# Context in 128 rows, two early loads on ScalarE's queue, query and key projected pair by pair

**Profile.** One profiled execution on the slowest core, in us unless ns is written; L12 is line 12 of the kernel. 1 busy time (PEld: TensorE's weight loads), 2 busy tenths in 40 slices (PEclk: granted clock), 3 DMA queues, 4 the chain that ended last, 5 costly groups with the idle time before them and its releaser, 6 DMA issues.

```text
span 236.4 us, 3613 instructions; the slowest of 8 cores (233.4 to 236.4 us)
## 1 busy us (share of the span) xinstructions
PE 218.4 (92%) x1449; PEld 194.0 (82%) x1449; DVE 100.2 (42%) x257; ACT 90.4 (38%) x217; POOL 18.2 (8%) x22
## 2 busy tenths in 40 slices
PE   7269999896999998999989999999989999999994
PEld 7169577784599988999869899999879789999883
DVE  2045999768241314785645252557343100000000
ACT  3021879333332355100340265676347233323230
POOL 6000016127000000000050000000000000000000
PEclk9858999998899999999999799999999999999999
DMA  6999998508020466345983047800043297889300
GB/s 115 256 401 287 312 360 297 204 7 265 1 90 3 180 227 216 133 177 177 291 281 144 0 172 211 328 1 3 0 164 97 97 340 226 298 295 308 137 0 19
DMA packets 7281, 42.09 MB, mean 178 GB/s; under 512 B 925, under 2 KB 1525, under 8 KB 2914
## 3 DMA queue, kind: packets, MB, share of 16 engines
q1 hardware_dynamic: 7266, 41.88, 52.6%
HBM read 41.76 MB, written 0.11 MB: 177 GB/s over the span
## 4 chain that ended last, share of the span: by engine, by line
PE 77%; DVE 12%; DMA 5%; POOL 2%; ACT 2%; issue 1%; SPq 1%; DVEq 0%
PE bank L171 67%; DMA ring<-w_qk 5%; DVE kz L507 2%; PE bank L1035 2%; DVE xn L454 2%; PE bank L780 2%; POOL prob L227 2%; PE bank L752 1%; DVE prob L519 1%; DVE cT L500 1%; DVE split_lo L477 1%; PE bank L173 1%; PE bank L174 1%; PE bank L175 1%; DVE mx L518 1%
## 5 line engine op out<-in xcount | busy, mean ns | idle before, releaser
L171 PE MATMUL bank<-xT,ring 128*128 128x112 f32 x592 | 71.7, 281 | 7.1 <-DMA ring<-w_qk 6.6
L171 PEld LDWEIGHTS bank<-xT,ring 128*128 128x128 f32 x592 | 70.6, 198 | 8.8 <-DMA ring<-w_qk 6.1
L171 PE MATMUL bank<-ring,hT 128*112 128x256 f32 x196 | 44.5, 379 | 0.0
L171 PEld LDWEIGHTS bank<-ring,hT 128*112 128x112 f32 x196 | 33.7, 177 | 6.6
L433 ACT ACTIVATE hT<-bank,cb_sb 128x112 f32<-128x112 f32 x64 | 17.2, 361 | 30.1 <-PE bank L171 30.0
L737 DVE SCALAR_TENSOR_TENSOR X<-bank,share,X 112x256 f32<-112x256 f32 x8 | 3.9, 484 | 49.6 <-PE bank L171 49.6
L780 PE MATMUL bank<-ident 128*128 128x128 f32 x92 | 15.1, 329 | 1.6 <-POOL ident L218 1.6
L780 PEld LDWEIGHTS bank<-ident 128*128 128x128 f32 x92 | 14.3, 239 | 1.8 <-POOL ident L218 1.6
L688 DVE CUSTOM_DVE_ANT_0 p<-bank,mask_sb 112x375 f32<-112x375 f32 x16 | 8.7, 548 | 8.7 <-PE bank L171 8.6
L171 PE MATMUL bank<-v,p1T 125*112 125x64 f32 x96 | 11.7, 258 | 0.0
L173 PE MATMUL bank<-split_hi,cTs_hi 128*125 128x512 f32 x24 | 11.1, 463 | 0.6 <-DVE split_lo L477 0.6
(11 more groups left out here) (189 smaller groups left out, 281.2 us busy)
## 6 DMA issues: line engine op xcount, KB each, us to landing
ring<-w_e SPq DMA_DIRECT2D x16, 1024.0 KB, 6.3
ring<-w_gu SPq DMA_DIRECT2D x4, 1024.0 KB, 6.4
ring<-w_f SPq DMA_DIRECT2D x3, 1024.0 KB, 6.1
ring<-w_wq SPq DMA_DIRECT2D x2, 1024.0 KB, 10.7
ring<-w_w SPq DMA_DIRECT2D x2, 1024.0 KB, 13.0
ring<-w_dn SPq DMA_DIRECT2D x4, 512.0 KB, 4.7
ring<-w_qk SPq DMA_DIRECT2D x2, 512.0 KB, 8.4
ring<-w_qk SPq DMA_DIRECT2D x1, 1024.0 KB, 13.4
```

The lines of the kernel that those rows point to most:

```text
L171: return nc.tensor.matmul(o, left, right, start=start, stop=stop)
```

**Old kernel.**

- time, median of 3: 239.72 us (238.85 to 240.01)
- profiled execution, span of the slowest core: 236.4 us
- spans of the 8 cores: 233.4 to 236.4 us
- mean granted clock of TensorE: 0.964 (slowest core)
- TensorE busy: 218.4 us (92%)
- VectorE, ScalarE, GpSimd busy: 42%, 38%, 8%
- read from HBM: 41.76 MB, 177 GB/s over the span
- TensorE waiting for `ring<-w_qk`, 0 to 75 us: 6.6 us, longest 5.9 us
- VectorE waiting for `ctx_sb<-ctx`: 8.1 us, once

**Reference program.**

```python
xn  = layernorm(x)                                   # 112 x 256
qkv = xn @ W_qkv + b_qkv                             # 256 x 3072: q, k, v of 16 heads of 64
k   = k + pos_enc
x   = x + softmax(q @ k.T / 8) @ v @ W_out + b_out
cn  = layernorm(ctx, ln1_g, ln1_b)                   # 375 x 256
ck, cv = cn @ wk, cn @ wv                            # 375 x 1024 each
x   = x + l2norm(layernorm(x) @ wq) @ (l2norm(ck).T @ cv) @ wo + bo
# then an MLP, a mixture of 16 + 2 experts, and layer 1 (attention, cross attention with MLP, 8 experts)
```

**Change tried.** The context is padded on the host to 128 rows (384 KB), and the compute instructions still read 125 of them. The loads of `ca` (80 KB of biases and gains) and of the context leave SyncE's queue, where they stood between `qk0` and `qk1`, and become the first two instructions of ScalarE. `rows` (571 KB) is loaded behind the chunk `ao` and no longer ahead of it. TensorE projects pair by pair, queries and then keys of a pair; the queries' semaphore is raised at the last pair.

```diff
-    x_in, ctx_in, mask_in = dram("x", [T, D]), dram("ctx", [CP, CH, D]), dram("mask", [T, S2])
+    x_in, ctx_in, mask_in = dram("x", [T, D]), dram("ctx", [P, CH, D]), dram("mask", [T, S2])
...
-            ctx, cT0 = esb("ctx_sb", [CP, CH, D]), esb("cT0", [P, KT, S2])
+            ctx, cT0 = esb("ctx_sb", [P, CH, D]), esb("cT0", [P, KT, S2])
...
                 for name, cols in CHUNKS:
-                    if name == "qk1":
-                        sp.dma_start(ca[:, :], ca_in).then_inc(s("ca_loaded"), 16)
-                        sp.dma_start(ctx[:, :, :], ctx_in).then_inc(s("ctx_loaded"), 16)
-                    if name == "ao":
+                    if name == "wq":
                         sp.dma_start(rows[:, :], rows_in.partition_broadcast(T)).then_inc(s("rows_loaded"), 16)
-                    if name == "wq":
                         sp.dma_start(cb[:, :], cb_in).then_inc(s("cb_loaded"), 16)
...
             @block.scalar
             def _(act):
+                act.dma_start(ca[:, :], ca_in).then_inc(s("ca_loaded"), 16)
+                act.dma_start(ctx[:, :, :], ctx_in).then_inc(s("ctx_loaded"), 16)
...
-                    V.tensor_scalar(ctx[:, m], ctx[:, m], cmv[:, m, 0:1], cstd[:, m:m + 1], ALU.subtract, ALU.mult).then_inc(s("c_norm"), 1)
+                    V.tensor_scalar(ctx[0:CP, m], ctx[0:CP, m], cmv[:, m, 0:1], cstd[:, m:m + 1], ALU.subtract, ALU.mult).then_inc(s("c_norm"), 1)
...
-                for half in range(2):
-                    for hp in range(4):
+                for hp in range(4):
+                    for half in range(2):
                         ins = qk(half, f"qk{hp // 2}", (hp % 2) * 512 + half * 2 * P, hp)
-                    ins.then_inc(s("a_qk"), 1)
+                        if hp == 3:
+                            ins.then_inc(s("a_qk"), 1)
```

More of the change, by code:

```diff
@@ L484, in _ @@
                 for m in range(CH):
-                    ins = V.bn_stats(cstats[:, m], ctx[:, m])
+                    ins = V.bn_stats(cstats[:, m], ctx[0:CP, m])
                 c.link(ins)
@@ L800, in _ @@
                     for m in range(CH):
-                        ins = nc.tensor.transpose(ps[4 + k][:, m * CP:(m + 1) * CP], ctx[:, m, tile(k)], ident[0:CP, 0:CP])
+                        ins = nc.tensor.transpose(ps[4 + k][:, m * CP:(m + 1) * CP], ctx[0:CP, m, tile(k)], ident[0:CP, 0:CP])
                     ins.then_inc(s("c_turned"), 1)
@@ L1177 @@
     shared = {n: np.ascontiguousarray(a) for n, a in shared.items()}
-    each = [dict(shared, x=np.ascontiguousarray(i["x"][b]), ctx=np.ascontiguousarray(i["ctx_1024"][b].reshape(CH, CP, D).transpose(1, 0, 2)),
+    each = [dict(shared, x=np.ascontiguousarray(i["x"][b]), ctx=np.pad(i["ctx_1024"][b].reshape(CH, CP, D).transpose(1, 0, 2), ((0, P - CP), (0, 0), (0, 0))),
                  mask=np.ascontiguousarray(i["mask_BxSxS2_ff0"][b])) for b in range(NCORES)]
```

**Effect.** The kernel now needs 1.5% less time.

The changed kernel took 236.55 us (median of 4, 235.17 to 236.71), the kernel before 239.36 us beside it (median of 4, 238.85 to 240.01). The ratio is 0.9852, 95% interval 0.9826 to 0.9877: faster by 1.5%, or about 3.5 us of 239.7, where 7.3 us had been forecast. The two medians by themselves lie only 2.8 us apart (ratio 0.988), so with 4 executions each the gain is known no better than 2.8 to 3.5 us. The time lies at the upper edge of the range (236.5). In some executions the cores of one die show a lower clock and a longer span; the ratios leave these out, and of the profiles only that of the kernel with the gap filled is of such an execution, by 1%. The profiled execution's slowest core spans 234.7 us in place of 236.4 us, the median of the 8 cores 232.2 in place of 235.1 us.

What follows compares the result with a forecast made beforehand. Bound by the arrival of the first loads: VectorE's long run starts at 12.4 in place of 20.1 us, gaining 7.7 (about 5 landing, about 3 clock and order), less 0.4 for small waits; 239.7 becomes 232.4 us, range 230.0 to 236.5.

Steps and rivals of the forecast that it cites:

- The loads of the early stretch: First loads: context lands at about 8 us in place of 12.78, `qk1` near 9 in place of 13.9.
- `qk0` lands up to 1 us later: First chunk of query and key weights: lands up to 1 us later than before, as it shares the engines.
- 16 matmuls on `qk0`, 16 on `qk1`, mostly at full clock: First projection on TensorE: ends near 11.9 us; with 0.5 for three transposes VectorE starts L500 near 12.4.
- clock and order: First projection on TensorE: about 3 us of the 7.7 us gain at VectorE's start, beside about 5 from earlier landing.
- `wk` and `wv` had slack: Loads needed behind the early stretch: come some 3 us earlier and keep up; 0.4 us taken off for small waits.
- the later stages shift as a whole: Later stages, held to be bound by TensorE: move as a whole, in a forecast gain of 7.3 us.
- The strongest way to the other side: Early loads: two queues divide one rate, `x` and `qk0` 2 us later, clock falls, about 241.5 us; slower 0.03.

Runs made afterwards that it cites:

- the kernel with the gap filled: The changed kernel with 7 dummy matmul calls in place of 2 between the transposes of x and the first projection; ratio 0.983 to the kernel before.

**Why the prediction was right in direction and twice too large.**

**What made the kernel faster.** The main cause is the layout of the context with 128 rows. Alone it makes the kernel 1.0% faster (ratio 0.990, 0.987 to 0.993), because the context is read at 8.9 us in place of 12.1 and TensorE gets the weights behind it in the queue 2.5 us earlier, at 10.7 in place of 13.2 us (medians of 8 cores; against the old loads on the same chip 2.7 and 2.0 us). Projecting pair by pair alone gives 0.3% (0.997, 0.995 to 0.999), moving the two loads to ScalarE's queue alone nothing (0.999, 0.997 to 1.001), and the whole change without that move gives all of it (0.984, against 0.984 with it on the same chip). The Trainium skill, page "DMA: Bandwidth & Descriptors", section "Why a DMA increments its semaphore by 16 and not by 1", says that a copy uses the largest number of DMA engines up to 16 that divides its rows, so 5 for 125 rows and 16 for 128. The traces agree: with 125 rows five context packets are in flight most of the time, with 128 rows up to 15 to 19, and the kernel before moved 256 GB/s with the context in flight and 410 GB/s behind it. The packets' records do not name the engine that carried each.

**The loads of the early stretch: right in kind.** The prediction said that TensorE is bound by its first loads, that the 125 rows hold up what follows them, and that the context would land near 8 us and `qk1` (the second chunk of query and key weights) near 9. In the changed kernel the context was read at 8.5 us (median), the last packet of `qk1` landed at 9.7 us (9.2 to 10.8), and TensorE never waited for `qk1` by itself. One reading was loose: before the change TensorE did not stand still until `qk1` came at 13.9 us, it did 8 matmuls from 6.85 us and then waited 5.9 us.

**"`qk0` lands up to 1 us later": missed.** The first chunk of weights, `qk0`, releases the first projection. On the slowest core this started at 9.13 us in place of 6.85, 2.3 us later, and 1.6 us later between the medians (8.4 for 6.8). The move of two loads to ScalarE's queue did it: with that move alone the projection started at 8.6 us, with the whole change but that move at 7.1. The Trainium skill, page "DMA: Bandwidth & Descriptors", section "Issuing engines are not separate DMA queues", says that the DMAs of different issuing engines run on the same 16 DMA engines and interleave; these starts agree.

**"16 matmuls on `qk0`, 16 on `qk1`, mostly at full clock": the step that failed.** The prediction counted on TensorE's full clock through the 32 matmuls of the first projection, so that VectorE's long run of work would start at 12.4 us; clock and order were worth about 3 us of a forecast gain of 7.7 at that point. TensorE was idle for 1.2 to 2.9 us before `qk0`, and on 6 of 8 cores the 32 matmuls ran slow for a part: they took 5.35 to 6.79 us, and 3.80 and 3.94 on the other two (the granted clock on the slowest core was 0.50 from 10 to 12 us). On the slowest core VectorE's run started at 16.40 us, 3.7 us earlier than before and not 7.7; on the two fast ones at 12.6 and 12.8, as forecast; on the median core at 14.4. Dummy matmuls put into the gap show the cause: with them the 32 took 3.80 to 4.07 us on all cores and the run started at 13.0 us (median), in place of 14.9 on the same chip.

**"`wk` and `wv` had slack", "the later stages shift as a whole": missed too, and this is why mending the clock brought no time.** `wk` and `wv` hold the weights for the context's keys and values, which ScalarE and then VectorE split. The prediction had `wk` come some 3 us earlier than before; its landing moved from 22.1 to 19.7 us (medians), and with the dummy matmuls it was 20.9 (20.2 without them on the same chip). Two kernels had VectorE's run start at 13 us: the one with the dummy matmuls, and the changed kernel with its two loads back on SyncE's queue. In both ScalarE waits 2.3 to 4.2 us for `wk`, VectorE waits for ScalarE on 14 of the 16 cores, and the stage from VectorE's run to the next LayerNorm of x takes 33.7 to 33.9 us in place of 32.7. Another 1.0 to 1.3 us goes behind that LayerNorm, where the clock falls on more of their cores (5 of 8 against 2) while TensorE waits for the normalised x; why on more was not tested. Their ratios are 0.983 and 0.984, that of the changed kernel 0.984. So a start at 13.0 or 12.8 us gave no more than one at 14.9, and nothing suggests that the forecast start at 12.4 us would have given 7.3 us.

**A loss not foreseen.** In the first profile every core had stretches at a granted clock of 0.81, and the part behind the first stages took 185.1 us in place of 183.4. In later runs, probably on another chip, the same kernel had none and 182.0 us there. Its ratio to the kernel before was 0.984, against 0.985 in the first runs, or 0.988 by their medians, so the stretches cost between nothing and about 1 us. They are not the main part of the shortfall, as without them the gain was 3.8 us where 7.3 us had been forecast.

**The strongest way to the other side** was that two queues only divide one rate, so that `qk0` comes 2 us later, `qk1` not before 13.9, and the time is 241.5 us. With only the two loads moved to ScalarE's queue the first part came true (`qk0` 1.8 us later, `x` 0.8 us). The second didn't: TensorE went on with `qk1` at 11.7 us (median) in place of 13.2, and the time stayed the same.

**What to carry to other kernels.**

Look at the row count of an early load before its bytes: 375 KB in 125 rows held up the 512 KB chunk behind it by 2.0 to 2.5 us, and three rows of padding took 1% off the kernel, while a second queue took nothing off and made the first loads later. When a first wait is shortened, look up the next load in the queue and the engine that waits for it before counting the gain: here it was `wk`, and it took back about half of the 2 us that a held clock had won; the clock of later stages took the rest. On 8 cores with one slowest to count, compare all cores at a few marks; the same instructions took 3.8 us on some and 6.8 us on others.

**What the runs showed of the hardware that was not expected.**

- The clock fell after short waits, and not by their length alone: in the changed kernel 1.24 us of idling on core 1 was followed by 32 matmuls in 6.77 us, 1.41 us on core 2 by the same 32 in 3.80 us.
- The granted clock in the records isn't always that of the matmuls. On the slowest core of the run with the queue alone it reads 1.00 from 12 to 16 us, where 24 matmuls took 5.24 us, 218 ns each; at full clock they take 117 ns. The duration of a known shape is the safer sign.
- A granted clock of 0.81 appeared on all 8 cores in one profile of the changed kernel and on none in the other, nor in any of the five other kernels run beside that one. On cores 0 to 3 its stretches were common to the die; on the other die cores 4 and 5 had the same stretches, and cores 6 and 7 others.
- Both loads that shared the early stretch took longer: with the 125-row context on ScalarE's queue its packets took 10.2 us from first to last in place of 5.4 on the same chip, and the first weight chunk came 1.8 us later.
